# Three result buffers, spread weight chunks, earlier tables and a dispatch buffer emptied during attention

**Trace summary.** How to read it: one execution, slowest core, us unless ns; L and a number is a source line. 1 busy time by engine, 2 the same in 40 slices (tenths; PEclk the granted TensorE clock), 3 DMA queues, 4 the chain that set the end, 5 groups by cost and what they waited for, 6 DMA issues and landing times.

```text
span 1244.9 us, 20720 instructions
## 1 busy us (share of the span) xinstructions
PE 1113.2 (89%) x6360; PEld 962.1 (77%) x6360; DVE 858.9 (69%) x1837; ACT 720.0 (58%) x1485; POOL 372.0 (30%) x458
## 2 busy tenths in 40 slices
PE   5758983799999999999999999999999999758884
PEld 4648873688788878888888888888888877657884
DVE  7455436687787787777878777787777777653436
ACT  5236431566766666766767676676767666413441
POOL 2714566220003363400154320124001043242550
PEclk9969996899999999999999999999999999968997
DMA  4556434020014114400022430011000022745425
GB/s 169 188 152 188 133 118 137 19 68 1 1 35 136 35 30 148 126 12 1 17 65 84 145 94 1 14 30 51 1 1 1 1 88 83 261 137 141 137 81 203
DMA packets 58602, 103.76 MB, mean 83 GB/s; under 512 B 12756, under 2 KB 41819, under 8 KB 57952
## 3 DMA queue, kind: packets, MB, share of 16 engines
q1 hardware_dynamic: 50816, 85.60, 22.4%
q0 software_dynamic: 7680, 16.84, 3.8%
HBM read 70.89 MB, written 40.16 MB: 89 GB/s over the span
## 4 chain that ended last, share of the span: by engine, by line
PE 75%; DVE 8%; issue 5%; ACT 4%; another core or an unknown queue 3%; DMA 2%; SPq 2%; POOL 0%; POOLq 0%; DVEq 0%; ACTq 0%
PE bank L1327 14%; PE bank L1329 14%; PE bank L1328 14%; PE bank L1546 9%; PE bank L1554 5%; PE bank L1556 4%; PE bank L1555 4%; PE bank L1571 2%; PE bank L1573 2%; PE bank L1572 2%; PE bank L1418 1%; PE bank L1338 1%; SPq L329 1%; DVE R L1135 1%
## 5 line engine op out<-in xcount | busy, mean ns | idle before, releaser
L1327 PE MATMUL bank<-R 128*128 128x512 f32 (+2 forms) x1056 | 407.3, 386 | 61.0 <-DVE X L996 23.0
L1328 PE MATMUL bank<-R 128*128 128x512 f32 (+2 forms) x1056 | 384.7, 364 | 0.0
L1329 PE MATMUL bank<-R 128*128 128x512 f32 (+2 forms) x1056 | 384.1, 364 | 0.0
L1327 PEld LDWEIGHTS bank<-R 128*128 128x128 f32 x1056 | 209.3, 198 | 101.5 <-issue 48.0
L1329 PEld LDWEIGHTS bank<-R 128*128 128x128 f32 x1056 | 208.7, 198 | 29.0
L1328 PEld LDWEIGHTS bank<-R 128*128 128x128 f32 x1056 | 209.9, 199 | 22.8
L1142 DVE TENSOR_REDUCE mx<-bank 128x1 f32<-128x512 f32 x256 | 174.5, 691 | 61.0 <-PE bank L1329 59.3
L736 ACT ACTIVATE work<-bank,mx 128x512 f32<-128x512 f32 x256 | 175.4, 690 | 59.1 <-DVE mx L1142 58.3
L1135 DVE SCALAR_TENSOR_TENSOR R<-bank,bias,R 128x512 fp32r<-128x512 f32 x192 | 143.7, 749 | 73.0 <-ACT R L730 71.6
L747 ACT ACTIVATE R<-bank 128x512 fp32r<-128x512 f32 x256 | 139.2, 598 | 65.9 <-PE bank L1546 65.3
L1155 DVE TENSOR_TENSOR R<-bank,R 128x512 fp32r<-128x512 f32 x256 | 167.6, 679 | 1.8 <-ACT R L747 1.0
(11 more groups left out here) (125 smaller groups left out, 1551.0 us busy)
## 6 DMA issues: line engine op xcount, KB each, us to landing
work<-in_ffn_w SPq DMA_DIRECT2D x34, 384.0 KB, 4.6
work<-xs_dram SPq DMA_DIRECT2D x96, 128.5 KB
w_dram<-work SPq DMA_DIRECT2D x16, 768.0 KB, 4.0
R<-w_dram SPq DMA_DIRECT2D x16, 768.0 KB
work<-in_codes SPq DMA_DIRECT2D x64, 128.0 KB
work<-in_scales SPq DMA_DIRECT2D x256, 32.0 KB
R<-y_dram SPq DMA_DIRECT2D x10, 512.0 KB, 6.8
xs_dram<-in_empty SPq DMA_DIRECT2D x34, 128.5 KB, 2.8
```

The lines of the kernel that those rows point to most:

```text
L1327: nc.tensor.matmul(out, ah, bh, start=(i == 0 and first), stop=False)
L1328: nc.tensor.matmul(out, ah, bl, start=False, stop=False)
L1329: last = nc.tensor.matmul(out, al, bh, start=False, stop=(i == n - 1))
```

**Timings so far.**

- time, median of 3 runs: 1246.82 us (1245.08 to 1254.68)
- profiled execution, its own time: 1246.72 us
- its span in the trace: 1244.9 us
- TensorE busy: 1113.2 us (89%)
- VectorE, ScalarE, GpSimd busy: 858.9, 720.0, 372.0 us
- DMA: 58602 packets, 103.76 MB
- hardware queue q1: 50816 packets, 85.60 MB, 22.4% of 16 engines' span
- chain that ended last: TensorE 75%, VectorE 8%, issue 5%, ScalarE 4%
- scatter of a result tile (L502, GpSimd, 96 times): 983 ns each; from issue to landing 3.7 / 5.4 / 11.0 us (least, median, most)
- empty rows (`xs_dram<-in_empty`, 34 times): 128.5 KB each

**Computes.**

```python
def ffn(h):                                # h: 2048 tokens x 256
    logits = h @ router_w.T                # 16 experts
    topk_w, topk_idx = top_k(softmax(logits), 2); topk_w /= sum(topk_w)
    shared = silu(h @ shared_gate_w) * (h @ shared_up_w) @ shared_down_w       # hidden 256
    # each token's two experts, hidden 128, by rows sorted by expert
    g = ragged_dot(xs, gate_w, group_sizes); u = ragged_dot(xs, up_w, group_sizes)
    dn = ragged_dot(silu(g) * u, down_w, group_sizes)
    return shared + zeros.at[sorted_tok].add(sorted_w[:, None] * dn)

x = x + 0.5 * ffn(layernorm(x))            # x: 4 x 512 x 256, float32
x = x + attention(layernorm(x))            # 16 heads of 128; weights = codes * block scales
x = x + 0.5 * ffn(layernorm(x))
```

**Change tried.** The copied results rotate over three buffers and six semaphores in place of two and four. The SiLU of a pair is written to `hr` and multiplied there in place. The shared expert's intermediate moves in part to the end of the row buffer. Nine weight chunks come ahead of the tiles of stage 0 in place of eleven, and the other nine are issued at chosen tile loads and split as `WITH_PAIR` says. In stage 0 VectorE makes the tables of tiles ahead of the shared expert's products, and TensorE reads the tiles' experts before its last early down product. The dispatch buffer of stage 1 is filled with empty rows during attention, whole regions, one after every second weight part; the 16 fills behind the counts are gone from that stage. Quarters 2 and 3 of stage 1 get a second copy of their normalised rows, so that the second scatter needs no wait for the first. Smaller moves (the order of the logits' matmuls, of chunk splits, of the late shared steps and of the positions of quarter 2) are left out below.

```diff
-PRE_CHUNKS = 11
+PRE_CHUNKS = 9
+WITH_PAIR = (2, 2, 1, 1, 1, 1, 1)
+CHUNK_AT = {2: 9, 3: 10, 4: 11, 6: 12, 8: 13, 10: 14, 12: 15, 14: 16, 15: 17}
+RESULTS = 3
-FILLS_FIRST = (NE, 12)
...
-        m.dnb = Pw[:, 0:2 * 2 * D].rearrange("p (b n) -> p b n", b=2)
+        m.dnb = c.cut(RESULTS * 2 * D).rearrange("p (b n) -> p b n", b=RESULTS)
+        m.hr = c.cut(4 * P).rearrange("p (b j n) -> p b j n", b=2, j=2)
...
-        m.res = [sem(f"res{i}") for i in range(4)]
+        m.res = [sem(f"res{i}") for i in range(2 * RESULTS)]
...
+    def empty_region(e):
+        rows = m.xs_dram[1][e * REGION:min((e + 1) * REGION, XROWS), :].rearrange("(a p) d -> a p d", p=P)
+        sp.dma_start(rows, t["empty"].unsqueeze(0).broadcast_to([rows.shape[0], P, ROW])).then_inc(s["empty"], 16)
...
-    def tile_loads(f, more_fills):
+    def tile_loads(f):
         sp.wait_ge(s[f"toff{f}"], 1)
-        sp.wait_ge(s["pads"], 32)
-        sp.wait_ge(s[f"fill{f}"], 16 * FILLS_FIRST[f])
+        if f == 0:
+            sp.wait_ge(s["pads"], 16)
+            sp.wait_ge(s["fill0"], 16 * NE)
...
-                if f == 0 and i >= 2 and i % 2 == 0 and PRE_CHUNKS + i // 2 - 1 < NCHUNK:
-                    chunk(PRE_CHUNKS + i // 2 - 1)
-                if i == FILLS_FIRST[f] < NE:
-                    sp.wait_ge(s["fill_on"], 16 * (NE - i))
+                if f == 0 and i in CHUNK_AT:
+                    chunk(CHUNK_AT[i])
                 if i >= NT:
                     sp.wait_ge(s["r_xt"], NPAIR * f + i // 2 - NT // 2 + 1)
-                    sp.wait_ge(m.res[i % 4], RES_F * f + 16 * ((i - NT) // 4 + 1))
+                    sp.wait_ge(m.res[i % (2 * RESULTS)], RES_F * f + 16 * ((i - NT) // (2 * RESULTS) + 1))
...
-    for c in range(STAGES, 9):
+    for c in range(STAGES, PRE_CHUNKS):
         chunk(c)
-    f0 = fills(0)
-    for _ in range(FILLS_FIRST[0] + 1):
-        next(f0, None)
-    for c in range(9, PRE_CHUNKS):
-        chunk(c)
-    tile_loads(0, f0)
+    fills()
+    tile_loads(0)
...
         for n in range(g * PARTS_G + (HG if g == 1 else 0), (g + 1) * PARTS_G):
             part(n)
+            e = (n - PARTS_G - HG) // 2
+            if n % 2 and e <= NE:
+                empty_region(e)
...
-    f1 = fills(1)
-    for _ in range(FILLS_FIRST[1] + 1):
-        next(f1, None)
-    tile_loads(1, f1)
+    tile_loads(1)
...
     def scatter(f, q):
...
+        copied = f == 1 and q >= 2
+        second = m.rows_2[:, QB * (q - 2):QB * (q - 1), :] if copied else rows
...
-                if k == 1:
-                    pool.wait_ge(s[("scat_a", "scat_b")[half]], 32 * n)
-                    place_of_results(f, 1, slice(tiles[0], tiles[0] + 2))
+                if k == 1 and not copied:
+                    pool.wait_ge(s[first], 32 * (QB * f + q + 1))
...
-                in_=m.dnb[:, i // 2 % 2, (i % 2) * D:(i % 2 + 1) * D], in_offset=None, bounds_check=last_row,
-                oob_is_err=False).then_inc(m.res[i % 4], 16)
+                in_=m.dnb[:, i // 2 % RESULTS, (i % 2) * D:(i % 2 + 1) * D], in_offset=None, bounds_check=last_row,
+                oob_is_err=False).then_inc(m.res[i % (2 * RESULTS)], 16)
...
+    pool.wait_ge(s["empty"], 16 * (NE + 1))
     scatter(1, 0)
     normalize(2)
+    st.link(nc.gpsimd.tensor_copy(m.rows_2[:, 0:QB, 0:D], m.rows[:, 2 * QB:3 * QB, 0:D]))
...
+    def second_rows(q, dst):
+        for i in range(QB):
+            n = QB * q + i
+            nc.scalar.activation(dst[:, i, 0:D], X[:, n, :], ACT.Identity, bias=m.rstd[:, 1, n:n + 1],
+                                 scale=m.rstd[:, 0, n:n + 1]).then_inc(s["xn2"], 1)
...
                 act.wait_ge(s["r_gu"], NPAIR * f + p + 1)
-                wait(act, s["r_h"], NPAIR * f + p - 1)
+                wait(act, s["r_ht"], NPAIR * f + p - 1)
                 gate = bank[2 + b][:].rearrange("p (j n) -> p j n", j=2)[:, :, 0:FE]
-                nc.scalar.activation(m.sgr[:, b], gate, ACT.Silu).then_inc(s["r_silu"], 1)
-                if f == 0:
-                    split_hi(1)
+                nc.scalar.activation(m.hr[:, b], gate, ACT.Silu).then_inc(s["r_silu"], 1)
+                if f == 0 and p < len(WITH_PAIR):
+                    split_hi(WITH_PAIR[p])
...
     xt_his("1", 3, 2)
+    second_rows(3, m.rows_2[:, QB:2 * QB, :])
     shared(1, 0)
...
     positions(0, 3, K0)
-    free_rows(0, CNT)
     split_lo(1)
+    counted(0, CNT)
+    free_rows()
+    tables_expert()
+    tables(0)
     shared_h(0, 0)
-    tables_expert()
     shared_h(0, 1)
-    shared_h(0, 2)
-    tables(0)
-    shared_h(0, 3)
-    shared_add(0, 0)
...
+        else:
+            word = tile_words(0)
         down(0, step)
```

More of the change, by code:

```diff
@@ L187, in build @@
         m.rows = Yw.rearrange("p (t d) -> p t d", t=NT)
+        m.sg_later = m.rows[:, NT - 4:NT, 0:D].rearrange("p (j i) d -> p j i d", j=2)
         m.yb = Yw[:, 0:TOPK * QB * D].rearrange("p (b k t d) -> p b k t d", b=1, k=TOPK, t=QB)
@@ L202, in build @@
         m.rwT = c.cut(KT * NE).rearrange("p (k e) -> p k e", k=KT)
-        m.sg = Pw[:, 4 * D:4 * D + 2 * S].rearrange("p (j n) -> p j n", j=2)
-        m.dnb = Pw[:, 0:2 * 2 * D].rearrange("p (b n) -> p b n", b=2)
-        m.sgr = Pw[:, 4 * D:4 * D + 4 * P].rearrange("p (b j n) -> p b j n", b=2, j=2)
-        m.hr = Pw[:, 4 * D + 4 * P:4 * D + 8 * P].rearrange("p (b j n) -> p b j n", b=2, j=2)
+        m.sg_first = Pw[:, 4 * D:4 * D + 2 * S].rearrange("p (j n) -> p j n", j=2)
+        c = Carver(Pw)
+        m.dnb = c.cut(RESULTS * 2 * D).rearrange("p (b n) -> p b n", b=RESULTS)
+        m.hr = c.cut(4 * P).rearrange("p (b j n) -> p b j n", b=2, j=2)
         Rw = work[:, O_RAW:WORK]
         m.stg = Rw.rearrange("p (b n) -> p b n", b=STAGES)
-        c = Carver(Rw, 2 * 4 * PART)
+        c = Carver(Rw, STAGES * CH - 3 * QB * NE)
         m.lg_sb = c.cut(2 * QB * NE)
         m.rk_sb = c.cut(QB * NE)
+        m.rows_2 = Rw[:, 0:2 * QB * ROW].rearrange("p (t d) -> p t d", t=2 * QB)
+        assert 2 * QB * ROW <= STAGES * CH - 3 * QB * NE
         m.raw = Rw[:, 0:2 * 4 * PART].rearrange("p (c b n) -> p c b n", c=2, b=4)
@@ L251 @@
 XS_F = 16 * (NR // NT)
-RES_F = 16 * (NR // 4)
+RES_F = 16 * (NR // (2 * RESULTS))
 def chunk_place(m, c):
@@ L264, in shared_banks, with shared_place, halves @@
     return (6, 0) if f == 0 and step < EARLY[0] else (0, 6)
+def shared_place(m, f, k):
+    if k < 2 * EARLY[f]:
+        return m.sg_first[:, k % 2].rearrange("p (i d) -> p i d", i=2)
+    return m.sg_later[:, k % 2]
+def halves(a):
+    return a.rearrange("p (i d) -> p i d", i=2)
 def batch_of(u):
@@ L317, in sync_program, with fills @@
     sp.dma_start(m.bias[:], t["attn_bias"].rearrange("p (a h) -> p a h", a=3)).then_inc(s["b_in"], 16)
[L318 to L323, removed]
+    sp.dma_start(m.xs_dram[0][SPARE:XROWS, :], t["empty"]).then_inc(s["pads"], 16)
+    def fills():
+        sp.wait_ge(s["frow0"], 1)
         for e0 in range(0, NE, 8):
@@ L326, in fills @@
                 m.frow[0:1, e0:e0 + 8], engines=[SP_ENGINE], min_val=0, max_val=XROWS - P)
[L327 to L330, removed]
-    def tile_loads(f, more_fills):
+            for v in at:
+                sp.dma_start(m.xs_dram[0][bass.ds(v, P), :], t["empty"]).then_inc(s["fill0"], 16)
+    def empty_region(e):
+        rows = m.xs_dram[1][e * REGION:min((e + 1) * REGION, XROWS), :].rearrange("(a p) d -> a p d", p=P)
+        sp.dma_start(rows, t["empty"].unsqueeze(0).broadcast_to([rows.shape[0], P, ROW])).then_inc(s["empty"], 16)
+    def tile_loads(f):
         sp.wait_ge(s[f"toff{f}"], 1)
-        sp.wait_ge(s["pads"], 32)
-        sp.wait_ge(s[f"fill{f}"], 16 * FILLS_FIRST[f])
+        if f == 0:
+            sp.wait_ge(s["pads"], 16)
+            sp.wait_ge(s["fill0"], 16 * NE)
         for half in ("scat_a", "scat_b"):
@@ L342, in tile_loads @@
             for i, v in enumerate(at, i0):
-                if f == 0 and i >= 2 and i % 2 == 0 and PRE_CHUNKS + i // 2 - 1 < NCHUNK:
-                    chunk(PRE_CHUNKS + i // 2 - 1)
-                if i == FILLS_FIRST[f] < NE:
-                    sp.wait_ge(s["fill_on"], 16 * (NE - i))
+                if f == 0 and i in CHUNK_AT:
+                    chunk(CHUNK_AT[i])
                 if i >= NT:
                     sp.wait_ge(s["r_xt"], NPAIR * f + i // 2 - NT // 2 + 1)
-                    sp.wait_ge(m.res[i % 4], RES_F * f + 16 * ((i - NT) // 4 + 1))
+                    sp.wait_ge(m.res[i % (2 * RESULTS)], RES_F * f + 16 * ((i - NT) // (2 * RESULTS) + 1))
                 sp.dma_start(m.rows[:, i % NT, :], m.xs_dram[f][bass.ds(v, P), :]).then_inc(m.xs_in[i % NT], 16)
-                next(more_fills, None)
     def y_loads(f, b):
@@ L360, in results_landed @@
     def results_landed(f):
-        for i in range(4):
-            sp.wait_ge(m.res[i], RES_F * (f + 1))
+        for sem in m.res:
+            sp.wait_ge(sem, RES_F * (f + 1))
     def part(n):
@@ L459, in pool_program, with marked @@
 def pool_program(nc, pool, m, s):
```

(134 more changed lines are left out.)

**After the run.** Run time went up by 81.4%.

The changed kernel took 2256.05 us (median of 10 runs, 2246.96 to 2264.50), beside 1245.39 us for the kernel before (10 runs, 1234.99 to 1254.68): a ratio of 1.814, with a 95% interval of 1.808 to 1.820. That is 1011 us more.

What follows compares the result with a forecast made beforehand. It took the expert stages' starts to be held by weight chunks and fills, and tile pairs by two result buffers; 12 us, 9 us, and 10 and 8 us for tiles sum to 39 us, giving 1207 us, range 1190 to 1226.

Steps and rivals of the forecast that it cites:

- the emptying on the queue of the weight parts: Attention: 34,944 extra packets, 192 us of queue time; 1270 us if a third stalled attention; little expected, chance of slower 0.03.
- The queue is mostly idle there: Weight-part queue during attention: loads run four parts ahead, so little of the 192 us of queue time was expected to stall.
- The gain of 39 us: Both expert stages: 12 and 9 us at their starts, 8 and 10 us in their tiles, nearly all on the path.
- Tiles, 18 us by a third buffer: Tiles of both stages: pairs at 3.33 us limited by two buffers, 0.4 us less each; 10 us in stage 1, 8 in stage 0.
- Start of stage 1, 9 us: Last positions to first tile, 34 us: without fills holding the queue until 1117, shared steps end last near 1115; 9 us net.
- The 1126.48 of the prediction: Stage 1: time in us taken for the first tile on TensorE, 34 us after the last positions at 1092.35.
- the extra copies: Stage 1, ScalarE: four copies of about 0.6 us each, costing some 2 us back.
- Start of stage 0, 12 us: Stage 0: tile loads stand behind a weight chunk; with nine chunks ahead, tiles flow from about 75 us, 12 us gained.

**Why the prediction was wrong.**

The prediction was 1207 us, 39 us faster; the kernel became 1011 us slower.

**The cause.** The change empties the second dispatch buffer during attention by one transfer for each region of 17 blocks of 128 rows. Such a transfer runs on a single DMA engine: its 68 long packets of 1.22 us follow one another, 83 us for 2184.5 KB, while the DMA engines move 32 GB/s in all at a mean share of 0.08. The weight parts of attention are issued behind it on the same queue, so GpSimd waits up to 83.3 us for scales, TensorE waits for GpSimd, and attention takes 1836.0 us in place of 830.9. Three runs show it. With the emptying alone added to the kernel before, the time was 2269.86 us beside 1259.77. With nothing changed but the shape, 16 blocks and one in place of 17, the changed kernel took 1255.13 us. With 34 blocks of 64 rows it took 1599.81 us, with waits of up to 42.3 us and the long packets two at a time: two engines, half the wait. The Trainium skill (DMA: Bandwidth & Descriptors, section "Why a DMA increments its semaphore by 16 and not by 1") states this rule: the number of engines is the largest one up to 16 that divides the slowest dimension of both sides, so 17 gives one, 34 two and 16 sixteen. The three runs agree with it.

**The step that failed.** The prediction saw this danger, the emptying on the queue of the weight parts, and priced it wrongly: "at the 88 ns and 16 engines of that queue's packets this is 192 us of queue time", of which it expected little to be felt. It took the shape of other transfers for granted, 34,944 packets of one row each, spread over 16 engines. The trace has 1088 long packets for the 16 regions, all one after another: about 1330 us of one engine. Their sum was less than half of what was priced (34,944 times 88 ns are 3075 us of engine time); that it lay on one engine is what the price left out. "The queue is mostly idle there" was true of its mean share and beside the point, because the loads behind a region did not land until it was through. Of a region's 83 us about 20 were hidden behind attention, and 63 were paid, 16 times (1009 us).

**The gain of 39 us** did not come either, and the emptying is not why: in the changed kernel everything outside attention takes 4 us more than before, and with the emptying as 16 blocks and one the kernel took 1255.13 us beside 1259.77, within the noise (ratio 0.9941 to 1.0002).

- *Tiles, 18 us by a third buffer.* The prediction took the two result buffers for the limit of 3.33 us a pair, from an estimate of how long each is held. The trace of the kernel before did not bear that out: ScalarE, which fills the buffers, waited for a landed result 8.1 us in all over both stages (1.0 us with three). And the tile loads became late in their place. By i mod 6, the first two of every six loads that wait (tiles 16 and 17, then 22 and 23) ask for the result of tile i-12 and not of tile i-16, and hold back the four behind them in the queue, whose own index asks for tile i-18, too early. TensorE's matmuls waited 31.7 us for tiles in place of 7.1. With the index put right, on top of the emptying as 16 blocks and one, the kernel took 1242.32 us in place of 1255.13, and the tiles of stage 1 ran for 75.7 us from first to last transpose in place of 81.9. But the third buffer shows no gain in pace even then: the last 14 steps from pair to pair in stage 1 took 50.3 us, and 49.1 in the kernel before, whose only trace is of another measurement (an execution of 1246.72 us). TensorE is busy 17.5 us of each 20 there, and 17.8 before. What sets 3.5 us a pair stays open; no run has three buffers alone.
- *Start of stage 1, 9 us.* The first tiles come 21.3 us after the last positions in place of 30.0 (1092.35 to 1122.36), 8.7 us gained. The 1126.48 of the prediction was not the first tile but the end of the second pair, which gains 12.4 us (transposed 34.8 us after the positions before, and 22.4 now), where some 11 were forecast before the cost of the copies. From the end of attention to those positions it became 3.7 us longer (27.2 from 23.5), where 2 us were expected for the extra copies; that the copies make all of it was not tried.
- *Start of stage 0, 12 us.* The prediction took a transpose at 99.54 us for the third pair of tiles, held up by a weight chunk. It was the sixth, and there was less to gain. In the changed kernel the sixth pair is transposed at 106.87 us, 7.3 us later. The first tile load is issued at 83.48 us in place of 77.47, behind the 16 fills, which go out from 62.5 to 77.9 us, where before it was from 52.95 to 69.0. And the fourth chunk among the tiles, which has to wait until an earlier one is split, now stands ahead of the seventh tile (issued at 95.69) in place of the ninth (91.69): the spread moved chunks from ahead of the tiles to among them, and nearer to the front. The stage's combine begins 12.3 us later than before, of which attention, beginning at 241.9 in place of 238.0, feels 3.9. With the index put right it still begins at 205.9 us; why the later tiles of stage 0 flow no faster stays open.

**What to carry to other kernels.**

A transfer's cost goes by how many DMA engines carry it, and that can hang on its outermost dimension: here a region took 83 us as 17 blocks, about 41 as 34 (68 long packets, two at a time), and 9.6 to landing as 16 (without the seventeenth). Look at that number before pricing one by bytes or packets, and cut 17 blocks into 16 and one. A low mean DMA share does not say that a queue is free; one engine can be full while the mean reads 0.08, and all that stands behind it waits. When the count of a ring of buffers changes, every index into it has to be looked at, also those that were right only because the old count divided another one.

**What was not expected of the hardware.**

- Moving the long transfer to another engine's queue did not take it out of the way: with eight such regions on ScalarE's queue the kernel took 1435.11 us, and weight loads of 384 KB landed after 27.1 us (median) in place of 4.6. The packets of both queues take turns on the one engine: a load's packet of 3,072 bytes goes behind each long one of 1.22 us.
- After stalls TensorE's clock is granted at half (0.50 in the window without work), yet its busy time in the whole kernel grew only from 1113.2 to 1132.6 us: at most 19 of the 1011 us are the clock's.
